# Routing steps of a two-layer kernel moved within the hand-written order of its sample loop

**Trace summary.** One profiled execution on the slowest core, in us unless ns is written; L12 is line 12 of the kernel. 1 busy time (PEld: TensorE's weight loads), 2 busy tenths in 40 slices (PEclk: granted clock), 3 DMA queues, 4 the chain that ended last, 5 costly groups with the idle time before them and its releaser, 6 DMA issues. The chain is left out here.

```text
span 2403.0 us, 44372 instructions
## 1 busy us (share of the span) xinstructions
PE 2060.9 (86%) x16522; PEld 1377.5 (57%) x16530; DVE 1672.0 (70%) x3645; ACT 871.6 (36%) x1698; POOL 893.8 (37%) x904
## 2 busy tenths in 40 slices
PE   3888988898898898898888889989899994778885
PEld 2563564564464455466456357667899993335443
DVE  5968668749848847847865973442466664899986
ACT  2031232133234133133123222213256652876782
POOL 2513313522632532442461362130566664443311
PEclk7898998999999898899899899698899997899997
DMA  3000000000000000000000000213422222110000
GB/s 106 9 2 14 1 2 15 15 7 14 10 13 14 6 14 16 2 18 11 6 19 3 14 14 8 75 57 120 128 72 72 71 70 83 35 36 10 5 9 14
DMA packets 70223, 72.76 MB, mean 30 GB/s; under 512 B 12865, under 2 KB 58610, under 8 KB 69874
## 3 DMA queue, kind: packets, MB, share of 16 engines
q1 hardware_dynamic: 61298, 51.82, 7.2%
q0 software_dynamic: 8704, 17.97, 2.3%
HBM read 38.12 MB, written 27.49 MB: 27 GB/s over the span
## 5 line engine op out<-in xcount | busy, mean ns | idle before, releaser
L664 ACT ACTIVATE a_prep<-ps 128x1536 f32<-128x1536 f32 (+1 forms) x112 | 155.6, 1389 | 431.9 <-PE ps L1310 321.1
L905 DVE TENSOR_REDUCE a_mpart<-ps 128x4 f32<-128x512 f32 x320 | 199.8, 682 | 54.6 <-PE ps L1251 42.8
L1845 ACT ACTIVATE b_hid<-ps,b_stage 128x128 f32<-128x128 f32 x576 | 164.1, 368 | 143.8 <-PE ps L1940 143.8
L1830 POOL DMA_INDIRECT rows_y<-b_orow,b_target x144 | 165.4, 1148 | 118.9 <-DVE b_orow L1917 116.1
L462 POOL TENSOR_TENSOR a_X<-a_X,a_txy 128x480 f32<-128x480 f32 (+14 forms) x240 | 179.2, 762 | 76.1 <-DVE a_txy L855 75.2
L456 POOL TENSOR_TENSOR a_K<-a_K,a_yU 128x480 f32<-128x480 f32 (+14 forms) x120 | 83.6, 696 | 304.6 <-DVE a_yU L850 304.2
L1129 PE MATMUL ps<-a_txy,cst 128*128 128x480 f32 (+14 forms) x480 | 179.3, 480 | 10.3 <-DVE a_txy L837 9.8
L1940 PE MATMUL ps<-b_hTp,b_stage 128*128 128x128 f32 x1152 | 153.9, 277 | 0.0
L1949 PE MATMUL ps<-b_stage,b_hid 128*128 128x128 f32 x1152 | 153.1, 276 | 0.3 <-ACT b_hid L1845 0.3
L1573 POOL DMA_INDIRECT rows_h<-a_mats,r_slot x112 | 112.4, 1003 | 79.8 <-DVE a_mpart L905 59.0
L1940 PEld LDWEIGHTS ps<-b_hTp,b_stage 128*128 128x128 f32 x1152 | 141.7, 194 | 0.0
(11 more groups left out here) (471 smaller groups left out, 4644.2 us busy)
## 6 DMA issues: line engine op xcount, KB each, us to landing
b_hrow<-rows_h SPq DMA_DIRECT2D x144, 65.0 KB, 1.9
b_w<-in_wexp SPq DMA_DIRECT2D x16, 514.0 KB, 10.4
c_got<-rows_y SPq DMA_DIRECT2D x32, 256.0 KB, 4.2
rows_h<-a_txy SPq DMA_DIRECT2D x19, 325.0 KB, 3.3
rows_y<-b_orow,b_target POOLq DMA_INDIRECT x144, 2.4
out<-xs SPq DMA_DIRECT2D x8, 256.0 KB, 2.3
cst<-in_const SPq DMA_DIRECT2D x1, 1865.5 KB, 15.0
rows_h<-a_mats,r_slot POOLq DMA_INDIRECT x112, 2.3
```

The lines of the kernel that those rows point to most:

```text
L664: nc.scalar.activation(Pt[:, at:at + width, :], ps[:, 4:4 + width, :], ACT.Exp).then_inc(e_exp.sem, width)
L905: nc.vector.tensor_reduce(mpart[:, i, j, 4 * g:4 * g + 4], ps[:, 4 + n % 4, :].rearrange("p (r j) -> p r j", r=4), AX.X, ALU.max).then_inc ...
L1830: nc.gpsimd.indirect_dma_start(yrows, bass.IndirectOffsetOnAxis(target[:, p % DEEP:p % DEEP + 1], 0), orow[:, p % DEEP, :], None).then_inc ...
L1845: last = nc.scalar.activation(hid[:, p % 2, f, :], ps[:, p % 2, 128 * f:128 * f + 128], ACT.Gelu, bias=stage[:, p % 3, AT_B1 + f:AT_B1 + f ...
```

**Timings so far.**

- median of 3 runs: 2404.77 us (2400.58 to 2413.34)
- the profiled execution's own time: 2404.83 us
- its span, first to last instruction: 2403.0 us
- mean granted PE clock: 0.901
- busy: PE, DVE, ACT, POOL: 2060.9, 1672.0, 871.6, 893.8 us
- begin pass, from POOL's first step (143.5) to L1011 (321.9): 178.4 us
- third loop pass, 518.1 to L1011 at 707.7: 189.6 us
- six loop passes, L1011 to L1011 (321.9 to 1479.4): 1157.5 us

**Reference program.**

```
h = layernorm(x) * (1 + cb) + sb
logits = -sum((h - keys)**2) + h @ rw.T + rb        # 16 per token
topv, topi = top_k(logits, 4)
w = softmax(topv)
x = x + gb * sum_k w[k] * expert[topi[k]](h)
```

**Change tried.** Within a loop pass the routing steps stand elsewhere in the order of each engine; the begin and end passes keep their order.

- DVE: the statistics (L1609, L1613) stand at the start of the pass, ahead of the back's first step, instead of among the row maxima. The copy of the logits stays behind L831 of distance 6. The steps L1630 to L1699 stood between L831 of distance 6 and L831 of distance 7, among the 16 weighted distances. Now L1630 stands behind L850 of distance 7, L1633 and L1636 behind L972, L1639 to L1658 within distances 8 and 9, and L1661 to L1699 between L831 of distance 10 and the first L939; L1702 right behind it. "part" and "into" stand at distance 11 (before: 9).
- ACT: L1579 and L1582 at the start; the exponential of the shift one group of L664 later, and so `turned`.
- PE: counts (L1750, L1751) behind L1129 of distance 9 (before: after four weighted distances); the turned shares a step later (before: distance 6); the bias product between the values of group 1 and the scores of group 3 (before: between those of group 0).
- POOL: the 16 scatters from distance 11 on, mostly one ahead of L456 and one behind it, and the last six behind distance 15 (before: from distance 7 on, the last two behind distance 15).
- `gaps` and `held` name later distances accordingly. `share` is multiplied ahead of the wait for the counts.
- The logits lose one of three products per tile: the row `krow` (`rb` minus the keys' squares), which was a product over one partition, is held on all 128 partitions and added by DVE as it copies the logits. This is so wherever a sample is routed, in the loop, in the end pass and ahead of the experts.

```diff
-    'act': ('bbffbbfbbfffbfbfffffbbbffbfffbfbbbbbbbbbrrbrrrrbbbrbrbbbbbbbbbfbfbbbb'),
+    'act': ('brrbffbbfbbfffbfbfffffbbbffbfffbfbbbbbbbbbbrrrrbbbbrbrbbbbbbbbfbfbbbb'),
-    'po': ('bbbbbbbfffffffffffffffbfffbfbbbfbbfrbbrfffrfrffrfffrrfffrfffrrfffrffrffrffrfffrr'),
+    'po': ('bbbbbbbfffffffffffffffbfffbfbbbfbbfbbffffffffffffrfrffrfrffrfrffrfrffrrfffrrrrrr'),
...
-                held = {("U", 4): V.hT(), ("X", 5, 0): V.htok(0), ("X", 6, 1): V.logc(), ("U", 7): V.counted(),
-                        ("X", 8, 0): V.turned(), ("X", 9, 1): V.part()} if routing else {("U", 4): V.begun()}
+                held = {("U", 4): V.hT(), ("X", 5, 0): V.htok(0), ("X", 6, 1): V.logc(), ("U", 10): V.counted(),
+                        ("X", 10, 0): V.turned(), ("X", 11, 1): V.part()} if routing else {("U", 4): V.begun()}
...
-            gaps = {"xT": e_yU(2), "back": e_yX(6), "log": e_yX(9), "count": e_yU(5), "turn": e_yX(12), "bias": e_yX(15)}
+            gaps = {"xT": e_yU(2), "back": e_yX(6), "log": e_yX(9), "count": e_yU(8), "turn": e_yX(16), "bias": e_yX(19)}
...
-    nc.tensor.matmul(ps[0:1, 0, 0:E], R.const("minus")[:, 0:1], R.ksq, start=True, stop=True,
+    nc.tensor.matmul(ps[:, 0, 0:E], R.const("ones"), R.ksq, start=True, stop=True,
...
-    nc.vector.tensor_copy(R.logit[:, :, 0:E], ps[:, 2, 0:NT * E].rearrange("p (t e) -> p t e", e=E)).then_inc(V.logc.sem, 1)
+    nc.vector.tensor_tensor(R.logit[:, :, 0:E], ps[:, 2, 0:NT * E].rearrange("p (t e) -> p t e", e=E),
+                            R.krow[:, :].unsqueeze(1).broadcast_to([128, NT, E]), ALU.add).then_inc(V.logc.sem, 1)
...
-        mm(out, R.const("ones")[0:1, :], R.krow[:, :], start=False, stop=False, skip_group_check=True)
```

More of the change, by code:

```diff
@@ L157 @@
     'pe': ('bbbbbbbbbfbbbbfbfbfbbbfffbbbbbbbbbbfbbbbbfffbbbbbbbbffbbbfbbbfbbbbfffbbbbbbffbbbbbffbbbbbrbbbbbfbbbb'
-           'bfbfbbbbfbbbbrfbffbbfrfbbbbbrbbbbfbbbfbbbfbfbfbbfbbbrfbfbbbfffbrbfbfbbbfbffbfffbbbbbbbffbffbbbbbbbbb'
+           'bfbfbbbbfbbbbrfbffbbfrfbbbbbbbbbfbbbfbbbfbfbfbbfbbbfbfbbbfffbbfbfbbbfrbrffbfffbbbrbbbbffbffbbbbbbbbb'
            'fffbbbbbbbfffbbbbfbfbbfbbbbbbbfffbbbbbbbfffbbbbbbbfffbbbbbbbfbbbbbbbfbbbbbbbbbfbbbbbbbfbfbb'),
-    'act': ('bbffbbfbbfffbfbfffffbbbffbfffbfbbbbbbbbbrrbrrrrbbbrbrbbbbbbbbbfbfbbbb'),
-    've': ('fbbfbfbbbbfffffffbbfbffffbfbfffffffffffbbbbffffbbbbffffbbrbbrfffrfbbbbffbbbbffbbbbffbbbbffbbbbffbbbb'
-           'ffbbbbfbfbfbbbfbfbfffrfrfrfbrbfbrbrrbrbrrrrrrbrbrbrbrfbrbrbrbbrbffbfbfbbbbffbfffbffffffffrfrffffffff'
-           'fbfffbfffffffffffbfffffffffffffffffffffbffffffffffffffbbbbbbfffbbbfffbb'),
-    'po': ('bbbbbbbfffffffffffffffbfffbfbbbfbbfrbbrfffrfrffrfffrrfffrfffrrfffrffrffrffrfffrr'),
+    'act': ('brrbffbbfbbfffbfbfffffbbbffbfffbfbbbbbbbbbbrrrrbbbbrbrbbbbbbbbfbfbbbb'),
+    've': ('frbrbfbfbbbbfffffffbbfbffffbfbfffffffffffbbbbffffbbbbffffbbbbfffrfbbbbffbbbbffbbbbffbbbbffbbbbffbbbb'
+           'ffbbbbfbfbfbbbfbfbfffrfffbbfbbbbbbbbfbbbbbbffbfbfbbbbffrbfffbrffrfffrfrfrrfrfrfrfffffrrfrfrfrrrrrrbf'
+           'rffbffrffrfffffffbfffffffffffffffffffffbffffffffffffffbbbbbbfffbbbfffbb'),
+    'po': ('bbbbbbbfffffffffffffffbfffbfbbbfbbfbbffffffffffffrfrffrfrffrfrffrfrffrrfffrrrrrr'),
 }
@@ L1465, in __init__ @@
         self.dest, self.free = sb("dest", [128, B * NT, TOPK]), sb("free", [128, E])[:, :]
-        self.slot, self.kr, self.krow = sb("slot", [128, NT, TOPK], I32), sb("kr", [128, E]), sb("krow", [1, E])
+        self.slot, self.kr, self.krow = sb("slot", [128, NT, TOPK], I32), sb("kr", [128, E]), sb("krow", [128, E])
         self.stats, self.mv = sb("stats", [128, NT, 6]), sb("mv", [128, NT, 2])
@@ L1504 @@
     VECTOR = (["stats"] * NT + ["mv"] * NT + ["xn"] * NT + ["padded", "logc"] + ["top"] * NT + ["shift"] + ["left"] * NT
-              + ["chosen", "seq", "share", "rank", "share", "rank", "share", "counted", "cum", "share", "cum", "eq", "pos", "pos",
+              + ["chosen", "seq", "share", "rank", "share", "rank", "share", "share", "counted", "cum", "cum", "eq", "pos", "pos",
                  "sel", "next", "slotf", "slot", "dest", "sel", "share4", "part", "into"])
@@ L1543, in route_begin_vector @@
     ve.wait_ge(*V.row())
-    nc.vector.tensor_tensor(R.krow[:, :], ps[0:1, 0, 0:E], R.const("rb")[0:1, :], ALU.add).then_inc(V.begun.sem, 1)
+    nc.vector.tensor_tensor(R.krow[:, :], R.const("rb"), ps[:, 0, 0:E], ALU.subtract).then_inc(V.begun.sem, 1)
 def route_begin_tensor(nc, pe, ps, R, V):
     pe.wait_ge(*V.begun(0))
-    nc.tensor.matmul(ps[0:1, 0, 0:E], R.const("minus")[:, 0:1], R.ksq, start=True, stop=True,
+    nc.tensor.matmul(ps[:, 0, 0:E], R.const("ones"), R.ksq, start=True, stop=True,
                      skip_group_check=True).then_inc(V.row.sem, 1)
@@ L1659, in route_vector @@
     yield
+    ve.wait_ge(*V.share(2))
+    nc.vector.tensor_tensor(R.share, R.share, R.total.unsqueeze(2).broadcast_to([128, NT, E]), ALU.mult).then_inc(V.share.sem, 1)
+    yield
     ve.wait_ge(*V.count())
@@ L1664, in route_vector @@
     nc.vector.tensor_tensor_scan(line(R.cum), R.const("fresh"), count, 0.0, ALU.mult, ALU.add).then_inc(V.cum.sem, 1)
-    yield
-    ve.wait_ge(*V.share(2))
-    nc.vector.tensor_tensor(R.share, R.share, R.total.unsqueeze(2).broadcast_to([128, NT, E]), ALU.mult).then_inc(V.share.sem, 1)
     yield
```

**Outcome.** Faster: a run takes 2.3% less time than it did.

The changed kernel takes 2355.9 us (median; 2334 to 2376) against 2404.5 for the kernel before: ratio 0.9768, 95% interval 0.9732 to 0.9805. The forecast was 2358. One execution, the 2376, is counted as slow, and the ratio and its interval go without it. The sum came out; several of its terms did not, and one loss was larger than all that the forecast had for its stretch. The profiled execution took 2355.3, its span 2353.5.

What follows compares the result with a forecast made beforehand. It took DVE to bound the weighted distances and PE the stretch from L939. Gains 0.5, 2.2, 6.3, 0.9 less losses 0.8, 1.2, 0.4 gave 7.5 a pass, 45 in six; with 2.0 outside the loop, 2404.8 became 2358, range 2342 to 2386.

Steps and rivals of the forecast that it cites:

- What was the bound where: Loop pass: DVE bounds the weighted distances, PE the stretch from L939; the middle stretch, distances 8 to 10, takes the routing.
- DVE among the weighted distances: First to last L945: removing 24 short routing steps from a full DVE gains 6.3 a pass, at most 6.6.
- the chain: Routing vector steps moved into L972 to L939: 16.8 against 15.99, loss 0.8; rival with it as new bound, chance 0.14.
- The 2.0 that I had added to PE's sum: Distances 8 to 10: products of distance 9 about 1.1 late, gap at the counts 0.9 more, raising PE from 14.7 to 16.7.
- Its wait ahead of the bias product: Behind L939: PE's L1764 waits about 0.3 for `yX` of distance 10, behind L939 and L1702.
- The collisions that I feared: DVE routing steps held back while POOL works: four run long, 2.8 us in all; with every collision the middle stretch takes 18.4.
- The first L945: From L935 to the first weighted distance: 5.4 instead of 7.56, gain 2.2, at least 1.2.
- The four products are 1.2: Logits on PE: dropping four one-row products gains 1.2 a pass, and 1.2 to 1.5 for sample 7.
- Scatters, "loss 0.4": Distances 11 to 15: late scatters delay L462 by 1.3, mostly hidden; loss 0.4 a pass, at most 6.5.
- nine scatters cost nothing behind L939: Last stretch before the change: L939 to L1011 took 53.44 with about nine scatters against 53.4 without any.
- The last stretch, "loss 1.2" and clock 1.00: Behind L939: bias product, part and into lose 1.2 a pass, between 1.0 and 3, with granted clock 1.00.
- the rival that ends slower: PE's waits at the gap of the counts lower the granted clock in the stretch PE bounds: 2418 with 20 us; chance 0.05.

Runs made afterwards that it cites:

- no_moves: Kernel before with the constant product out of the logits and the 16 scatters late, choice, ranks and slots unmoved: 2376.7 us, ratio 0.9872.
- product_only: Kernel before with only the constant product taken out of the logits, krow added by DVE instead: 2381.0 us, ratio 0.9897.
- stats_only: Kernel before with only the statistics moved to the start of the pass: 2405.7 us, ratio 0.9991 to before.
- product_wide: Kernel before with the one-row product in the logits replaced by a 128-row product giving the same: 2394.2 us, ratio 0.9941.
- turn_filled: Changed kernel with 22 idle 128 by 128 products on TensorE at the turn of the loop: 2379.9 us, ratio 0.9888 to before.
- pause_late: Changed kernel with two of PE's distance 12 steps put ahead of three L1325 steps: 2339.8 us, ratio 0.9706 to before.

**Why the prediction came out, and where it failed.**

**What was the bound where** was right: DVE among the weighted distances (6.7 gained, 6.3 forecast), PE behind L939, and a middle stretch that takes the chain at small cost (0.3 lost, 0.8 forecast). The 0.3 holds a gain that I did not count, as the late scatters alone take L972 to L939 from 15.54 to 13.92; against no_moves, where they are late as well, the loss is 0.9. The 2.0 that I had added to PE's sum for standing at the gap of the counts was mis-sized: PE waited there in one of six passes, for 0.2. Its wait ahead of the bias product was 0.2 to 0.3, as forecast. The collisions that I feared hardly came. Of DVE's routing steps, L1645, L1655, L1681 and L1693 took 0.85 to 0.97 in the mean before and 0.17 to 0.27 after, while L1648 went the other way, 0.21 to 0.48. The product of the earlier trace rows, L1655, is L1656 after; in the loop no step of POOL runs beside it any more. Over the loop and the end pass, where the earlier trace rows had 0.973 in the loop:

```profile
L1656 DVE TENSOR_TENSOR a_mats<-a_mats x7: 211/213/215, 437.9 to 1477.8; 128x64 f32<-128x64 f32 x7
```

**The first L945** was mis-sized: gain 3.5, forecast 2.2. I took the third pass as the pattern (7.56), and it was among the shortest of six (mean 8.34, up to 9.4). The spread was the clock falling within the logits, which the third pass did not show.

**"The four products are 1.2"** was mis-sized: 1.7 at full clock, 2.4 in the mean over passes, and 25 us in all alone, of which some 17 are traced. For sample 7 the wait fell by 2.5 where I had 1.2 to 1.5. I priced the product by its distance to the next start and not by the length of a tile with and without it.

**Scatters, "loss 0.4"**, has the wrong sign: alone they gain 8 us, or 1.3 a pass. The argument that nine scatters cost nothing behind L939 was right, and said nothing of the seven ahead of it. Their price stood in the earlier trace rows as 4.42 against 3.14 and 15.99 against 13.63; I gave all of it to the moved chain.

**The last stretch, "loss 1.2" and clock 1.00**, failed: it lost 3.8, against 1.6 with the 0.4 of the scatters. I had the mechanism as the rival that ends slower, with its cause in waits at the counts; those waits hardly came, yet the half clock did, later, with PE full. That is 2.2 a pass more than forecast, as much as the steps ahead of it brought beyond theirs. Nothing ties the one to the other in the prediction: that the total agrees to 2 us is luck.

**What sets the late half clock stays open.** Counted by the third L939 to L872 above 13 us: none of the 24 passes of the four profiles that keep the scatters early (before, product_only, stats_only, product_wide), and 34 of 60 in the ten that have them late. The latter differ in more than scatters, and the begin pass of turn_filled has the late half clock without any. The short waits of PE ahead of it do not sort the passes either. From DVE's L831 of distance 9 to that of distance 11 PE is idle 0 to 0.3 us in the 24 passes and 0 to 1.3 us in the 60. In no_moves it is idle 0.00 in all six, and three have the late half clock and three have not. A longer pause was not tried: the run meant for it made none.

**What to carry to other kernels.**

Price a part by the mean over all passes of a loop and not by one, and a product by what the group takes with and without it. When a step is moved away, look at what it cost where it stood as well as what it will cost where it goes. Once TensorE is the bound, a microsecond taken off elsewhere counts only as far as the granted clock holds. And edits need not add up: the product alone gave 25 us, the late scatters alone 8, the moves on top of the late scatters 0, and all together some 50 to 60.

**What the runs showed of the hardware.**

- A one-row product between 128-row products costs 0.42 us a tile of tokens, a 128-row product in its place 0.22.
- The clock goes to half with TensorE busy 17.97 of 18.0 us, and in pause_late for 30 us on end (0.53). The changed kernel takes 2334.2 us at a mean granted clock of 0.912 and 2366.1 at 0.894. The kernel before, whose profile has no late half clock, keeps between 2395 and 2415 in all its runs, 0.8%. That the spread comes from the late half clock is likely and not shown, as only one run of each measurement was profiled.
- An indirect transfer issued on GpSimd ahead of a step that was ready holds it back: L456 began 0.53 us after its operand was there, behind a scatter of 1.06.
- The end pass, from POOL's first step to L1011, is nearly the same work in all kernels and took 168 to 185 us in their profiles.
